# Deeper x prefetch, merged weight loads and an accumulating residual transfer in a recurrent MoE block

### What does this kernel compute?

```python
xn = layernorm(x)
# s: minGRU-like recurrence, in plain form h_t = (1-z_t) h_{t-1} + z_t (relu(hidden_t)+0.5)
hidden, gate = split(xn @ W_hg)                 # 128 -> 2 * 256
z = sigmoid(gate)
s = scan(h) @ W_out                             # 256 -> 128
# g: mixture of 16 experts (F = 64), top 2 by softmax weight, and one shared expert
shared = silu(xn @ Sg) * (xn @ Su) @ Sd
cw = softmax probabilities of the top 2, zero elsewhere
routed = sum_e cw[:, e] * ((silu(xn @ Wg[e]) * (xn @ Wu[e])) @ Wd[e])
out = x + s * silu(routed + shared)
```

### What was edited?

Four separate things are changed together. x of chunks 0 to 3 is loaded in the prologue and x of chunk c+4 during chunk c. Eleven weight arrays become four, and the three that feed `stage` are loaded on ScalarE's queue; `stage` moves from `prod` to the second half of `cw`; the lo part of the up weights is made on GpSimd in four quarters. The residual is no longer loaded and added by VectorE: VectorE writes s*g into `x_out` and a GpSimd-queue transfer adds x to it in place, except for the last chunk. In chunk 0 several steps move (`LATE`, `CW0`), and the prologue's warm-up products go from 24 to 19.

```diff
-WARM = 24
+WARM = 19
+LATE = 3
+CW0 = 4
...
-        stage = prod[:, :, :].rearrange("p k n -> p (k n)")
+        stage = cw[:, 1].rearrange("p b n -> p (b n)")
...
             load_x(Chunk(0, 0))
-            sp.dma_start(view("g", NB * P), Wg).then_inc(s_w["g"], 16)
-            sp.dma_start(view("u", NB * P), Wu).then_inc(s_w["u"], 16)
+            sp.wait_ge(s_w["front"], 16)
             load_x(Chunk(0, 1))
-            sp.dma_start(down_view("o", NH * P), W_out).then_inc(s_w["o"], 16)
-            sp.dma_start(down_view("sd", P), Sd).then_inc(s_w["sd"], 16)
-            sp.dma_start(down_view("d", NB * P), Wd).then_inc(s_w["d"], 16)
+            sp.wait_ge(s_w["u"], 16)
+            sp.dma_start(w_down[:, :], W_down).then_inc(s_w["down"], 16)
+            load_x(Chunk(1, 0))
+            load_x(Chunk(1, 1))
 
             def chunk(ch, c):
-                if has(c, 2):
-                    load_x(ch.at(2))
-                if has(c, -2):
-                    sp.wait_ge(s_stored[ch.par], ch.at(-2).dma())
-                sp.dma_start(x_out[:, ch.par], xT_tiles[ch.i * 2 + ch.par]).then_inc(s_xres[ch.par], 16)
+                if c == NCH - 2:
+                    sp.dma_start(x_last[:, :], xT_tiles[NCH - 1]).then_inc(s_xlast, 16)
                 if has(c, -1):
                     store(ch.at(-1))
+                if has(c, 4):
+                    load_x(ch.at(4))
                 if has(c, 1):
-                    spread(ch.at(1), has(c, -1))
+                    spread(ch.at(1))
...
             def store(ch):
-                sp.wait_ge(s_add, ch.n(1, 1))
+                sp.wait_ge(s_res[ch.par], ch.dma())
...
+            # GpSimd
+            pool.wait_ge(s_hi_w, len(WCOLS))
+            for h in range(4):
+                w = slice(off["u"] + h * NB * P // 4, off["u"] + (h + 1) * NB * P // 4)
+                nc.gpsimd.tensor_tensor(w_lo[:, w], stage[:, w], w_hi[:, w].bitcast(F32), ALU.subtract)\
+                  .then_inc(s_lo_u, 1)
+            def residual(ch):
+                pool.wait_ge(s_sg, ch.n(1, 1))
+                pool.dma_start(x_out[:, ch.par], xT_tiles[ch.i * 2 + ch.par], accum_op=ALU.add)\
+                  .then_inc(s_res[ch.par], 16)
             def chunk(ch, c):
+                if has(c, -1):
+                    residual(ch.at(-1))
                 if has(c, 2):
                     rstd_of(ch.at(2))
...
-            act.dma_start(view("r", E), Wr).then_inc(s_w["r"], 16)
-            act.dma_start(view("hg", 4 * P), W_hg).then_inc(s_w["hg"], 16)
-            act.dma_start(view("s", P), Sg).then_inc(s_w["s"], 16)
-            act.dma_start(stage[:, off["s"] + P:off["s"] + 2 * P], Su).then_inc(s_w["s"], 16)
+            act.dma_start(stage[:, 0:off["g"]], W_front).then_inc(s_w["front"], 16)
+            act.dma_start(view("g", NB * P), W_gate).then_inc(s_w["g"], 16)
+            act.dma_start(view("u", NB * P), W_up).then_inc(s_w["u"], 16)
...
-            def gate_out(ch):
+            def gate_out(ch, reused):
                 dve.wait_ge(s_gsil, ch.n(1, 1))
                 dve.wait_ge(s_rec, ch.n(1, 1))
-                nc.vector.tensor_tensor(sg[:, :], p_rec[:, :], ffn_gate[:, :], ALU.mult).then_inc(s_sg, 1)
-            def add_out(ch):
-                dve.wait_ge(s_sg, ch.n(1, 1))
-                dve.wait_ge(s_xres[ch.par], ch.dma())
-                nc.vector.tensor_tensor(x_out[:, ch.par], sg[:, :], x_out[:, ch.par], ALU.add).then_inc(s_add, 1)
+                if reused:
+                    dve.wait_ge(s_stored[ch.par], ch.at(-2).dma())
+                nc.vector.tensor_tensor(x_out[:, ch.par], p_rec[:, :], ffn_gate[:, :], ALU.mult).then_inc(s_sg, 1)
...
                 # VectorE, ScalarE and TensorE, chunk 0
-                late = 1 if c == 0 else 0
+                late = LATE if c == 0 else 0
...
                 # TensorE
-                    if c == 0 and k == 2:
+                    if c == 0 and k == CW0 - 1:
                         transpose_cw(ch, False)
```

More of the change, by code:

```diff
@@ L40, in dma, with recurrent_moe_block @@
         return self.i * (16 * times) + 16 * times
-def recurrent_moe_block(nc, x, xT, W_hg, W_out, Wr, Wg, Wu, Wd, Sg, Su, Sd, out, S):
+def recurrent_moe_block(nc, x, xT, W_front, W_gate, W_up, W_down, out, S, E, F):
     T, D = x.shape
-    E = Wr.shape[1]
-    F = Wg.shape[1] // E
     NCH = T // CT
@@ L49, in recurrent_moe_block @@
     SEQS = CT // S
-    assert D == P and NB + 1 == NF and NCH % 2 == 0 and NCH >= 4 and CT % S == 0
+    assert D == P and NB + 1 == NF and NCH % 2 == 0 and NCH >= 8 and CT % S == 0
     x_tiles = x.rearrange("(c t p) d -> c p t d", p=P, t=TT)
@@ L91, in recurrent_moe_block @@
         x_out = sb("x_out", [P, 2, CT])
+        x_last = sb("x_last", [P, CT])
         xn = sb("xn", [P, TT, P])
@@ L125, in recurrent_moe_block @@
         sg = sb("sg", [P, CT])
-        stage = prod[:, :, :].rearrange("p k n -> p (k n)")
-        assert at <= NF * CT
+        stage = cw[:, 1].rearrange("p b n -> p (b n)")
+        assert at <= NB * CT
         psum = lambda name: ctx.enter_context(nc.psum_tensor(name, [P, CT], F32))
@@ L136, in recurrent_moe_block @@
         p_cw = psum("p_cw")
-        s_w = {name: sem(f"w_landed_{name}") for name, _ in WCOLS + DCOLS}
-        s_hi_w, s_lo_w = sem("weights_hi"), sem("weights_lo")
+        s_w = {name: sem(f"w_landed_{name}") for name in ("front", "g", "u", "down")}
+        s_hi_w, s_lo_w, s_lo_u = sem("weights_hi"), sem("weights_lo"), sem("up_weights_lo")
         s_const0, s_const = sem("ident_zeroed"), sem("constants_ready")
-        s_xin, s_xres, s_stored = sem2("x_landed"), sem2("residual_landed"), sem2("out_stored")
+        s_xin, s_res, s_stored = sem2("x_landed"), sem2("residual_added"), sem2("out_stored")
+        s_xlast = sem("last_residual_landed")
         s_cws, s_cwa, s_cwb = sem("cw_stored"), sem2("cw_first_half"), sem2("cw_second_half")
@@ L158, in recurrent_moe_block @@
         s_down = sem("down_done")
-        s_rec, s_gsil, s_sg, s_add = sem("rec_out_done"), sem("ffn_gate_done"), sem("sg_done"), sem("out_added")
+        s_rec, s_gsil, s_sg = sem("rec_out_done"), sem("ffn_gate_done"), sem("sg_done")
         s_tsil, s_tsg, s_tadd, s_tail = (sem("tail_ffn_gate_done"), sem("tail_sg_done"), sem("tail_out_added"),
@@ L166, in recurrent_moe_block, with chunks @@
         ROUTER_STEPS = 9
-        def chunks(engine, chunk, end=None):
+        def chunks(engine, chunk, last_pairs=1):
             chunk(Chunk(0, 0), 0)
             chunk(Chunk(0, 1), 1)
-            with engine.Fori(1, NCH // 2 - 1) as i:
+            with engine.Fori(1, NCH // 2 - last_pairs) as i:
                 chunk(Chunk(i, 0), None)
                 chunk(Chunk(i, 1), None)
-            chunk(Chunk(NCH // 2 - 1, 0), NCH - 2)
-            chunk(Chunk(NCH // 2 - 1, 1), NCH - 1)
+            for c in range(NCH - 2 * last_pairs, NCH):
+                chunk(Chunk(c // 2, c % 2), c)
         def has(c, d):
@@ L188, in view @@
             return stage[:, off[name]:off[name] + n]
-        def down_view(name, n):
-            return w_down[:, down_at[name]:down_at[name] + n]
         @block.sync
@@ L195, in load_x @@
             def load_x(ch):
-                if isinstance(ch.i, int) and ch.i == 0:
-                    pass
-                else:
+                if not isinstance(ch.i, int) or ch.i > 0:
                     sp.wait_ge(s_norm, ch.at(-2).n(1, 1))
-                c = ch.i * 2 + ch.par
-                sp.dma_start(x_in[:, ch.par], x_tiles[c]).then_inc(s_xin[ch.par], 16)
+                sp.dma_start(x_in[:, ch.par], x_tiles[ch.i * 2 + ch.par]).then_inc(s_xin[ch.par], 16)
             load_x(Chunk(0, 0))
-            sp.dma_start(view("g", NB * P), Wg).then_inc(s_w["g"], 16)
@@ L219, in chunk @@
                 if has(c, 1):
-                    spread(ch.at(1), has(c, -1))
+                    spread(ch.at(1))
             def store(ch):
-                sp.wait_ge(s_add, ch.n(1, 1))
-                sp.dma_start(out_tiles[ch.i * 2 + ch.par], x_out[:, ch.par]).then_inc(s_stored[ch.par], 16)
-            def spread(ch, reused):
+                tile = out_tiles[ch.i * 2 + ch.par]
+                sp.wait_ge(s_res[ch.par], ch.dma())
+                sp.dma_start(tile, x_out[:, ch.par]).then_inc(s_stored[ch.par], 16)
@@ L228, in spread @@
+            def spread(ch):
                 sp.wait_ge(s_cwT, ch.n(1, 1))
-                if reused:
-                    sp.wait_ge(s_cwb[ch.par], ch.at(-2).dma(2))
                 sp.dma_start(cw_dram[ch.par].rearrange("e (t n) -> (e t) n", t=TT), cwT[:, :]).then_inc(s_cws, 16)
                 sp.wait_ge(s_cws, ch.n(16, 16))
-                if reused:
-                    sp.wait_ge(s_q, ch.at(-2).n(NB, NB))
                 for half, landed in ((0, s_cwa), (1, s_cwb)):
@@ L242, in spread @@
                           .then_inc(landed[ch.par], 16)
-            spread(Chunk(0, 0), False)
-            chunks(sp, chunk)
+            spread(Chunk(0, 0))
```

(87 more changed lines are left out.)

### What did one profiled run look like?

The page is one execution under the profiler, slowest core; times in us unless marked ns, Lnnn a source line. Parts: engine busy times, 40 slices in busy tenths (PEclk is TensorE's granted clock), DMA queues, the critical chain, the costliest instruction groups (busy, mean ns, idle before and its releaser), DMA issues.

```text
span 468.0 us, 6242 instructions
## 1 busy us (share of the span) xinstructions
PE 439.3 (94%) x1632; PEld 287.7 (61%) x1632; DVE 347.6 (74%) x985; ACT 201.5 (43%) x376; POOL 25.9 (6%) x45
## 2 busy tenths in 40 slices
PE   7764999999999999999999999999999899999996
PEld 6543656666566566656656666665666566666663
DVE  4834788787686977768697777869777686978664
ACT  3712533626344362634436263433626344362621
POOL 1101001010010101001010100001010010100000
PEclk9795999999999999999999999999999999999999
DMA  6073270733709073470907336190733609072550
GB/s 230 1 161 68 64 165 23 168 83 96 152 20 210 22 166 83 95 144 29 209 22 163 87 95 154 28 199 22 168 81 96 137 28 215 24 162 66 114 115 22
DMA packets 33196, 48.98 MB, mean 105 GB/s; under 512 B 2336, under 2 KB 12320, under 8 KB 33184
## 3 DMA queue, kind: packets, MB, share of 16 engines
q1 hardware_dynamic: 32464, 48.31, 45.3%
q10 hardware_dynamic: 720, 0.53, 0.4%
HBM read 44.11 MB, written 4.72 MB: 104 GB/s over the span
## 4 chain that ended last, share of the span: by engine, by line
PE 41%; DMA 32%; SPq 7%; DVE 4%; issue 3%; ACT 3%; ACTq 0%; DVEq 0%
DMA x_in<-in_x 27%; PE p_ffn L710 13%; SPq L241 6%; PE p_gate L627 5%; DMA cw_scratch<-cwT 5%; PE p_lin L627 5%; PE p_gate L629 4%; PE p_gate L628 4%; PE p_lin L629 4%; PE p_lin L628 4%; ACT silu_g L324 2%; DVE stats L391 1%; DVE prod L455 1%; PE p_rec L720 1%; ACT cwT L341 1%
## 5 line engine op out<-in xcount | busy, mean ns | idle before, releaser
L710 PE MATMUL p_ffn<-prod,w_down 128*128 128x512 f32 x288 | 148.0, 598 | 0.1
L627 PE MATMUL p_gate<-xT_hi,w_hi 128*128 128x512 f32 x176 | 124.2, 706 | 17.6 <-ACT silu_g L324 17.6
L324 ACT ACTIVATE silu_g<-p_gate 128x512 f32<-128x512 f32 x144 | 84.1, 593 | 118.7 <-PE p_gate L629 106.8
L445 DVE TENSOR_TENSOR prod<-p_lin,silu_g 128x512 f32<-128x512 f32 x144 | 97.9, 680 | 15.4 <-PE p_lin L629 12.3
L455 DVE TENSOR_TENSOR prod<-prod,cw 128x512 f32<-128x512 f32 x128 | 86.4, 677 | 2.4 <-DVE lg L460 1.2
L627 PE MATMUL p_lin<-xT_hi,w_hi 128*128 128x512 f32 x176 | 71.8, 408 | 0.0
L627 PEld LDWEIGHTS p_gate<-xT_hi,w_hi 128*128 128x128 f32 x176 | 33.7, 192 | 59.8 <-issue 32.5
L629 PE MATMUL p_gate<-xT_hi,w_lo 128*128 128x512 f32 x176 | 70.4, 400 | 0.0
L628 PE MATMUL p_gate<-xT_lo,w_hi 128*128 128x512 f32 x176 | 70.0, 398 | 0.0
L628 PE MATMUL p_lin<-xT_lo,w_hi 128*128 128x512 f32 x176 | 69.8, 396 | 0.0
L629 PE MATMUL p_lin<-xT_hi,w_lo 128*128 128x512 f32 x176 | 69.8, 396 | 0.0
(11 more groups left out here) (63 smaller groups left out, 359.5 us busy)
## 6 DMA issues: line engine op xcount, KB each, us to landing
cw<-cw_scratch SPq DMA_DIRECT2D x64, 512.0 KB, 8.3
x_in<-in_x SPq DMA_DIRECT2D x16, 256.0 KB, 10.6
x_out<-in_xT SPq DMA_DIRECT2D x16, 256.0 KB, 10.4
out_xT<-x_out SPq DMA_DIRECT2D x15, 256.0 KB, 2.0
prod<-in_Wg SPq DMA_DIRECT2D x1, 512.0 KB, 5.7
prod<-in_Wu SPq DMA_DIRECT2D x1, 512.0 KB, 6.8
w_down<-in_Wd SPq DMA_DIRECT2D x1, 512.0 KB, 7.3
cw_scratch<-cwT SPq DMA_DIRECT2D x16, 32.0 KB, 1.8
```

The lines of the kernel that those rows point to most:

```text
L324: nc.scalar.activation(silu_g[:, par], p_gate[par][:, :], ACT.Silu).then_inc(s_silu, 1)
L445: nc.vector.tensor_tensor(prod[:, f], p_lin[par][:, :], silu_g[:, par], ALU.mult).then_inc(s_p, 1)
L627: nc.tensor.matmul(acc, w_hi[:, w], hi, start=start, stop=False)
L710: nc.tensor.matmul(p_ffn[:, :], w_down[:, at0:at0 + P], prod[:, f], start=f == 0, stop=f == NF - 1)\
```

### What were the times without the change?

| | before |
|---|---|
| median of 3 runs | 469.24 us (467.78 to 471.26) |
| profiled execution, time / span | 469.81 us / 468.0 us |
| TensorE busy | 439.3 us (94%) |
| VectorE busy | 347.6 us (74%) |
| ScalarE busy | 201.5 us (43%) |
| GpSimd busy | 25.9 us (6%) |
| x load, issue to landing, median of 16 | 10.6 us, 256 KB |
| residual load, median of 16 | 10.4 us, 256 KB |
| `cw` spread, median of 64 | 8.3 us, 512 KB each |

### What happened to the run time?

Run time went down by 4.3%.

The changed kernel takes 449.3 us (449.07 to 449.48, 4 runs) against 469.26 us for the kernel before (four runs): a ratio of 0.957, with a 95% interval of 0.954 to 0.961. The profiled execution has a span of 447.8 us, 20.2 us less than before.

The account below looks back on a forecast made before the run. TensorE was taken to bound the kernel, with only waits and slow stretches to win back: 10.5 + 7.0 + 2.3 + 1 = 20.8 us, less about a microsecond for new waits in chunk 0, giving 449.5 us, range 444 to 457.

Parts of the forecast that it names:

- the mechanism: VectorE's fixed order holds it at statistics of x queued behind the spread of cw; loading x four chunks ahead removes both waits.
- the steady chunks: Between 60 and 440 us, VectorE's wait for x reaches TensorE as 7.0 us, which early x should win back.
- chunk 0: TensorE's 10.5 us wait for silu in chunk 0 should go, with about 1.6 and 0.7 us of half-clock loss after it.
- the start: Merged loads and fewer warm-up products may bring the first products about 1 us forward.
- the low clock after it: After chunk 0's long wait TensorE's slowed clock loses about 1.6 and 0.7 us, 2.3 us in the sum, which come back.
- new waits in chunk 0: New waits in chunk 0 were to take back about a microsecond of the gain.
- The residual: Taking the add off VectorE frees 9.4 us of it over 14 chunks, but nothing is counted since TensorE does not wait there.
- its danger: Accumulating transfer outlasting its six or seven slots makes each chunk's cw some 3 us late: about 490 us; slower given 0.04.

### Why the prediction came out right, and where its terms were off

The forecast was 449.5 us (444 to 457); the kernel took 449.3 us. The direction, the mechanism and the total were right. That the total came within 0.2 us is luck: three terms were mis-sized, the steady chunks by 5.1 us too little, chunk 0 by 3.6 us too much and the start by 1.1 us too much, and these errors nearly cancelled.

**The main cause: x comes in time.** The forecast said that VectorE, working in a fixed order, was held by x queued behind the 2 MB spread of `cw`, and that this reached TensorE as 10.5 us in chunk 0 and as small waits in the later chunks. That is the measured cause. With the x loads alone moved four chunks ahead, the kernel took 444.64 us against 468.37 us, a ratio of 0.949 (0.945 to 0.953). With the rest of the change kept and x put back two chunks ahead, it took 467.6 us, 0.997 (0.995 to 1.000). It is the lead that counts: with x still issued behind the spread, and still 10.5 us on its way, but a chunk earlier, the kernel took 444.61 us.

**The steady chunks were under-sized: 7.0 us forecast, 12.1 us measured.** The forecast took the 7.0 us which the trace lists as TensorE's waits for silu between 60 and 440 us. From chunk 1's first `p_rec` product to chunk 14's the time fell from 354.04 to 341.91 us, and with early x alone to 341.90 us. Each of the 12 waits stands for about 0.43 us more than is listed ((12.1 - 7.0) / 12). One example: the chunk from 119.78 us took 27.78 instead of 26.30 us, 1.48 us more, with one listed wait of 1.02 us. From the start of the `p_ffn` row ahead of the wait (125.14 us) to the second `p_gate` product behind it (127.51 us) went 2.37 us, where one slot earlier it was 1.09 us (122.89 to 123.98): 1.28 us lost. Of the 0.26 us that are not listed, 0.16 us lie under the end of the `p_ffn` row, which is drawn 1.02 us long, though at full pace the row behind a `p_rec` row as long starts 0.86 us after it (122.03 and 122.89 us); and the first product after the wait took 0.33 us to the next one instead of 0.23 us. The remaining 0.20 us fell at `p_lin`, whose first product started 0.09 us late at 128.06 us and again took 0.34 instead of 0.23 us to the next. The Trainium skill, in "Perfetto Trace Analysis", section Identifying the Most-Contended Engine, says that a high share of matmul busy time is no good measure of how near TensorE is to its limit, since its instructions are pipelined. This trace agrees: its rows show TensorE busy through 5.1 of the 12.1 us that could be won in these chunks.

**Chunk 0 was right in its gain and wrong in its price.** The forecast gave 10.5 us for the wait and 2.3 us for the low clock after it, 12.8 us together. With early x alone the time from chunk 0's `p_rec` to chunk 1's fell by 12.9 us (40.03 to 27.15). But the forecast put only "about a microsecond" on new waits in chunk 0, and with the full change this stretch fell by 8.2 us only: 4.7 us were given back. The cause is the shifted order in chunk 0 (`LATE` 3 and `CW0` 4). With these two put back, and all else of the change kept, the time is 445.37 us instead of 449.3, and the stretch 27.07 instead of 31.87 us; which of the two costs how much was not tried. In the changed kernel the router chain of chunk 1 comes two to three slots later on VectorE, and TensorE waits 2.2 us for its result; it also waits 3.4 us for `prod` before it, and then has a mean clock of 0.66 for 5 us, about 1.7 us of work. The kernel with these two put back has a wait of 3.3 us and a stretch at half clock as well, but between 15 and 20 us, where VectorE is busy for 4.79 of 5 us. That VectorE sets the pace there anyway, and so makes the low clock cheap, is read from the windows and wasn't tried by itself.

**The merged loads did not bring the start forward.** The forecast counted 1 us for them and for fewer warm-up products. The first `p_gate` product started at 11.91 us, before at 11.58 us. The statistics of the first chunk began at 5.24 instead of 3.96 us, because x landed later, so the shorter warm-up only left TensorE waiting 1.3 us for the normalised x. With `LATE` and `CW0` put back, the merged loads, the shorter warm-up, the reordered start, GpSimd's split and the accumulating residual together took 0.7 us more than early x alone (445.37 and 444.64 us). All of that lies before chunk 0's first `p_rec` product, which started at 27.64 instead of 26.47 us; the parts were not separated from each other. In the full change, whose order in chunk 0 wins 0.9 us here, it started at 26.73 us, in the kernel before at 26.61 us: the 1 us did not come.

**The residual was rightly given nothing, and its danger did not come.** The forecast counted nothing for the add taken from VectorE. The accumulating residual alone gave 466.76 against 468.37 us, 0.996 (0.994 to 0.998), while x was late; with x early no gain of it is seen. The way to a slower kernel was said to be an accumulating transfer that holds up SyncE's queue until `cw` comes late. It landed in 4.6 us (median of 15), with 0.92 us to issue. In a steady chunk the store behind it was issued at 141.49 us, and the x load that comes next in the queue at 151.30 us, still held by its own wait: 9.8 us of slack. The Trainium skill, in "DMA: Bandwidth & Descriptors", section Anatomy of one DMA, fits a transfer of this queue as 2.0 us plus its bytes at 436 GB/s, which makes an estimate of 2.6 us for 256 KB; the measured 4.6 us, for one that adds and runs beside other transfers, decides here.

### What carries over to other kernels?

Where an engine works in a fixed order, a late load for work two chunks ahead stops the present chunk too; here it stood three steps behind the engine that the waits view named. Compare when a load is issued with when it is needed before making the load itself faster. Size such waits by the distance between the same instruction in successive chunks, not by listed idle time, which here showed 7.0 of 12.1 us. A bundle that comes out as forecast can still hold a part that costs: early x alone was 4.7 us faster than all four parts together.

### What did the runs show that was not expected?

Each of TensorE's 12 listed waits for silu in the steady chunks cost about 0.43 us more than its listed length: a chunk with a listed wait of 1.02 us was 1.48 us longer. In that chunk 0.16 us lay under the drawn end of the row before, and the rest in the slower first products and a late start behind the wait.

The 256 KB load of x took 10.5 us behind the spread and about 3 us ahead of it, on the same queue, and both kernels took the same time within 0.3 us (444.61 and 444.84 us).

With the front weights in one load of 392 KB instead of four loads of as many bytes, and the gate weights behind it on the same queue, the first statistics came 1.28 us later (5.24 instead of 3.96 us), although the number of transfers fell and x was issued only 0.14 us later (0.89 and 0.75 us). Which of the moves did it was not tried.
